# Asking for both halves of y together, and splitting the second up weights before the last copy, at the seam of a three-stage layer kernel

### Which function is being tuned?

```python
# layer 2, feed-forward: x is layer 2's normalised input
base_out = jnp.einsum('bsi,oi->bso', x, base_w) + base_b
delta = jnp.einsum('bse,bsr,eor->bso', combine, res_hidden, B)
x3 = residual + base_out + delta * SCALING
# layer 3: y is a per-batch 64x64 mix of x3 over the channels, plus a bias
out = jnp.einsum('boi,bih->boh', agg_w, x) + agg_b[:, :, None]
logits = jnp.einsum('bsh,hn->bsn', y, gate_w)              # 8 experts, sum of the top 2 weighs the latent path
h = jax.nn.relu(jnp.einsum('bsh,hi->bsi', y, up_w)) ** 2   # 1024 -> 2048
shared_out = jnp.einsum('bsi,ih->bsh', h, down_w)          # 2048 -> 1024
```

### Which lines change?

The request for piece 1 moves up in GpSimd's order, to directly behind the request for piece 0, ahead of the low part of tile 14's y. Its wait for the stores of tile 14 is dropped; the wait that is left (`y3_stored` at 32*(NT//2+1)) covers the stores of tiles 0 to 7, all 1024 tokens of both pieces. ScalarE's copy of the second up block into its high part moves from the start of the last stage to ahead of the copy of the last tile's y, with a wait for the last product of the stage (`o_mm`).

```diff
@@ -1162,12 +1162,10 @@
                 pool.wait_ge(base_mm, NT)
                 pool.wait_ge(y3_stored, 32 * (NT // 2 + 1))
                 first["y"](pool, 0)
+                first["y"](pool, 1)
             if has[2]:
                 pool.wait_ge(y3_hi, s - 1)
                 pool.tensor_tensor(y3s[1][:], y3[:], y3s[0][:].bitcast(F32), ALU.subtract).then_inc(y3_lo, 1)
-            if isinstance(s, int) and s == NT:
-                pool.wait_ge(y3_stored, 32 * NT)
-                first["y"](pool, 1)
             if has[1]:
 
                 pool.wait_ge(x3_made, 2 * s)
@@ -1229,6 +1227,8 @@
             if isinstance(s, int) and s == NT + 1:
                 act.wait_ge(base_mm, NT)
                 first["up_hi"](act, 0)
+                act.wait_ge(o_mm, 2 * NT + 4)
+                first["up_hi"](act, 1)
             if has[2]:
                 act.wait_ge(y3_made, 2 * (s - 1))
                 act.wait_ge(y3_stored, 32 * (s - 1))
@@ -1548,8 +1548,6 @@
 
         def load(T):
             act.dma_start(x3b[:, T % 2, :], tile_of(SC["x3b"], T)).then_inc(x3b_loaded[T % 2], 16)
-
-        first_up_hi(act, 1)
 
         def norm(half):
```

### Where does the old version spend its time?

The page is one execution under the profiler, slowest core; times in us unless marked ns, Lnnn a source line. Parts: engine busy times, 40 slices in busy tenths (PEclk is TensorE's granted clock), DMA queues, the critical chain, the costliest instruction groups (busy, mean ns, idle before and its releaser), DMA issues.

```text
span 1846.4 us, 22240 instructions
## 1 busy us (share of the span) xinstructions
PE 1736.7 (94%) x8396; PEld 1412.8 (77%) x8396; DVE 823.8 (45%) x1453; ACT 459.5 (25%) x694; POOL 340.0 (18%) x186
## 2 busy tenths in 40 slices
PE   7899847989899999999899999999999999999997
PEld 3578736878678888888668888888777888888876
DVE  4256578986524433443323333333272333333326
ACT  2344323423311111111132222221123222222212
POOL 1000011234223333333221111111201111111110
PEclk9899969999899999999999999999999999999999
DMA  8277323557533323323651111111292111111114
GB/s 309 97 189 191 119 70 132 176 190 266 165 98 117 94 89 113 105 95 95 186 184 56 57 46 45 45 45 46 89 339 73 46 46 46 45 45 45 46 58 160
DMA packets 126803, 205.80 MB, mean 111 GB/s; under 512 B 14436, under 2 KB 82092, under 8 KB 126124
## 3 DMA queue, kind: packets, MB, share of 16 engines
q1 hardware_dynamic: 109428, 154.21, 26.5%
q0 software_dynamic: 11264, 27.27, 4.6%
q10 hardware_dynamic: 6048, 23.46, 3.9%
HBM read 143.01 MB, written 61.89 MB: 111 GB/s over the span
## 4 chain that ended last, share of the span: by engine, by line
PE 72%; DVE 7%; DMA 5%; issue 1%; SPq 1%; ACT 1%; POOL 0%; DVEq 0%; ACTq 0%
PE pd L1411 24%; PE pu L1411 23%; PE l_po L1411 18%; PE pf L1411 2%; PE l_py L1385 1%; PE l_pr L1369 1%; DMA scratch_x<-l_x 1%; DVE row_peak L836 1%; DMA l_base_lo<-scratch_y_lo 1%; DVE y1T L861 1%; DMA X<-scratch_x 1%; SPq L446 1%; DMA scratch_y_lo<-y_out_lo 1%; PE l_pc L1335 1%; DVE z_lo L876 1%
## 5 line engine op out<-in xcount | busy, mean ns | idle before, releaser
L1411 PE MATMUL pd<-down_hi,hid_hi 128*128 128x512 f32 x640 | 250.0, 391 | 2.9 <-issue 2.9
L1411 PE MATMUL pu<-l_base_hi,up_hi 128*128 128x512 f32 x640 | 251.0, 392 | 0.0
L1411 PE MATMUL pu<-l_base_lo,up_hi 128*128 128x512 f32 x640 | 250.8, 392 | 0.0
L1411 PE MATMUL pu<-l_base_hi,up_lo 128*128 128x512 f32 x640 | 250.8, 392 | 0.0
L1411 PE MATMUL pd<-down_hi,hid_lo 128*128 128x512 f32 x640 | 249.6, 390 | 0.0
L1411 PE MATMUL pd<-down_lo,hid_hi 128*128 128x512 f32 x640 | 249.3, 390 | 0.0
L1534 POOL TENSOR_TENSOR down_lo<-raw,down_hi 128x1024 fp32r<-128x1024 f32 x40 | 100.5, 2512 | 710.1 <-ACT down_hi L1547 710.1
L1699 DVE TENSOR_TENSOR hid_lo<-hidden,hid_hi 128x512 fp32r<-128x512 f32 x64 | 44.8, 700 | 401.4 <-ACT hid_hi L1608 401.4
L1639 DVE TENSOR_TENSOR acc<-pd,acc 128x512 f32<-128x512 f32 x224 | 143.9, 685 | 56.2 <-PE pd L1411 53.4
L1602 ACT ACTIVATE hidden<-pu 128x512 f32<-128x512 f32 x64 | 38.3, 598 | 469.7 <-PE pu L1411 469.7
L1411 PEld LDWEIGHTS pd<-down_hi,hid_hi 128*128 128x128 f32 x640 | 120.1, 188 | 29.2 <-issue 3.7
(11 more groups left out here) (244 smaller groups left out, 2853.1 us busy)
## 6 DMA issues: line engine op xcount, KB each, us to landing
X<-scratch_x SPq DMA_DIRECT2D x256, 64.0 KB, 2.6
l_x<-scratch_x SPq DMA_DIRECT2D x32, 512.0 KB, 4.3
raw<-in_up SPq DMA_DIRECT2D x32, 512.0 KB, 3.5
raw<-in_down SPq DMA_DIRECT2D x32, 512.0 KB, 4.1
x_in<-in_x SPq DMA_DIRECT2D x16, 512.0 KB, 4.2
scratch_x<-x_in SPq DMA_DIRECT2D x16, 512.0 KB, 3.7
scratch_x<-l_x SPq DMA_DIRECT2D x16, 512.0 KB, 5.6
scratch_y2T<-y2T SPq DMA_DIRECT2D x16, 512.0 KB, 3.0
```

The lines of the kernel that those rows point to most:

```text
L1411: mm = pe.matmul(out, lhs[a], rhs[b], start=first and n == 0, stop=last and n == len(pairs) - 1)
```

### How long did it take before?

| | |
|---|---|
| median of 3 runs | 1849.39 us (1847.98 to 1849.57) |
| the profiled execution's own time | 1848.27 us |
| its span in the trace | 1846.4 us |
| PE busy | 1736.7 us (94%) |
| DVE / ACT / POOL busy | 823.8 / 459.5 / 340.0 us |
| DMA | 205.80 MB, 111 GB/s over the span |
| granted PE clock, mean | 0.973 |

### What did the forecast say?

PE was taken as the bound around the seam, where it waits for y. Removing 2.28 us of wait and about 1.5 us of slow clock gives 3.8 us, 3.2 us after deductions: 1846.2 us, range 1844.3 to 1849.3 us.

### What happened to the run time?

Change in run time: -0.36%.

| | before | after |
|---|---|---|
| median of 11 runs | 1851.36 us (1847.98 to 1853.92) | 1843.72 us (1840.32 to 1847.59) |
| ratio, 95% interval | | 0.9964 (0.9954 to 0.9974) |
| span of the profiled execution | 1846.4 us | 1843.9 us |
| PE busy | 1736.7 us | 1736.0 us |
| PE waiting for y | 6.1 us (3.83 + 2.28) | 3.5 us |

The change makes the kernel faster: 0.36% of 1851.36 us is 6.7 us, with 4.8 to 8.5 us by the interval. (The median of before was 1849.39 us over its first three runs and is 1851.36 us over eleven. The quotient of the two medians, 0.9959, lies within the interval too.)

What follows compares the result with a forecast made beforehand.

Steps and rivals of the forecast that it cites:

- The second wait is a matter of when the request goes out: PE's 2.28 us wait for y's second piece at the seam comes from requesting it only after tile 14's low part is stored.
- The pieces go through the queue one after the other, and the first isn't delayed: Loads of y: with both pieces queued at about 900 us, the second directly follows the first, which lands at 917.4 us.
- The rival that gave 1858 us: Both y pieces share the queue, the first lands some 12 us later and PE idles that long; no separate chance given.
- Piece 1 takes 17 to 19 us behind piece 0 and lands just before it is needed: Second y load: lands between 934.5 and 936.5 us, just before PE finishes the first piece at 936.74 us.
- The sum: 2.28 us of wait and 1.5 us of half clock behind it, less 0.6 us for new collisions, 3.2 us in all: PE at the seam: idle time and seven slow matmuls go, together 3.8 us; 3.2 us are left after deductions.
- The collisions that 0.6 us was taken off for: GpSimd's earlier residual-sum store competing with the first piece, and little slack for ScalarE and the first down weights.
- The first wait stays: PE's wait for the first piece of y at the seam, 3.83 us, remains.
- Its half-clock matmuls stay: The slow matmuls that go with PE's first wait for y remain; no size given.
- The early split only guards the product that uses it: Earlier split of the second up weights is off the path and only guards the up product using them.

### Why was the prediction right in its direction, and too small in its gain?

The main cause of the outcome: the second half of y (piece 1), asked for only when tile 14's store had finished, landed 40.7 us behind the first request for y and so set the end of the last stage's opening, which is the time from that request to the turn of the gate (the small transposes ahead of up product 3). Asked for early it lands at 32.7 us, ahead of TensorE, which is then bound by its own work. The opening is 53.57 us before and 47.95 us after in the two traces, and from there to the end the kernel takes 894.6 us in both. The mean opening of the four traces that have an early request and the early split of the second up weights (two of the change, and two of a kernel that sends the request 5.7 us behind the first) is 47.85 us, against 53.7 us as the mean of the two that have the late request. The difference of 5.9 us is 0.9968 of 1851.4 us; measured were 0.9964 (0.9954 to 0.9974) and, in a second set of runs, 0.9971 (0.9958 to 0.9985).

The forecast was 1846.2 us, 3.2 us less than the 1849.39 us it started from, with 1844.3 us as the lower end of its range. The median of the changed kernel is 1843.72 us, 0.6 us below that end. The interval of the ratio, set on 1849.39 us, gives 1840.9 to 1844.6 us and reaches only 0.3 us into the range. The direction was right; the size wasn't, as the measured gain is 6.7 us (4.8 to 8.5).

- *The second wait is a matter of when the request goes out.* Right. With only the split moved the ratio was 1.0002; with the request sent 5.7 us behind the first one, by dropping its wait for the store, and the split moved too, it was 0.9966.
- *The pieces go through the queue one after the other, and the first isn't delayed.* Right: piece 0's low part landed 17.9 us after its issue, against 18.2 us before. The rival that gave 1858 us, both pieces sharing the queue, is refuted by this.
- *Piece 1 takes 17 to 19 us behind piece 0 and lands just before it is needed.* Too slow: it landed 32.7 us behind the first request and piece 0 at 902.28 + 17.9 = 920.2 us, 18.8 us behind it, so it took 13.9 us. The 19.18 us of before held other traffic too: from the second request to the landing, 918.9 to 939.0 us, the DMA engines moved 292 GB/s or 5.9 MB, and piece 1 is 4.2 MB of them. After, between the two landings, they moved 330 GB/s or 4.6 MB. This margin is what let TensorE profit when it came to piece 1 sooner than in the trace of before: with the request sent 5.7 us behind the first one it came to it at 35.4 us, 2.7 us behind the landing.
- *The sum: 2.28 us of wait and 1.5 us of half clock behind it, less 0.6 us for new collisions, 3.2 us in all.* This is the step that failed, in its size. Both terms were there (2.28 us, and 1.59 us for the half clock). But the wait was taken for the whole that piece 1's late landing cost, and it was only what was left of it. The 13 matmuls at half clock (1.2 GHz, 0.43 us apart) behind the first wait cost TensorE about 2.5 us of its own (the first gate product took 8.09 us with them, and 5.55 us without one in the run with only the split moved), and before they cost the kernel nothing, as they were passed in front of a load that hadn't landed. In the same run the wait for piece 1 was 5.58 us; the opening was no shorter for it, 53.90 us. With the early request that time counts: in two traces of the kernel that sends the request 5.7 us behind the first one, the opening was 46.62 us with no such matmul and 48.97 us with 14. From the late landing to TensorE's own pace the gain is thus 4.6 to 7.3 us by the run (53.57 less 48.97, 53.90 less 46.62), and the 3.8 us that the two terms came to was below the least of these.
- *The collisions that 0.6 us was taken off for* did not come. The first down weights were there 41.5 us behind the first request, against 44.6 us before, and no wait of TensorE for them shows up to 1000 us in the trace of after.
- *The first wait stays.* Right: 3.53 us against 3.83 us. *Its half-clock matmuls stay* missed: 13 before, 7 after. But this number varies by itself (0 and 14 in two traces of one kernel), so it is chance and not an effect of the change.
- *The early split only guards the product that uses it.* Right, and the guard is worth something. Tile 14's store takes 21 instead of 13.9 us beside the longer queue of loads, ScalarE's copy of the last y waits for it, and with the split left behind that copy the second up block was ready only 32.3 and 32.4 us behind the first request: in one trace TensorE waited 2.19 us for it, in the other it came to the block just as it was ready, behind 13 half-clock matmuls, and the opening took 49.14 and 49.31 us. That is a cap of 53.7 - 49.2 = 4.5 us on the gain, or 0.9976; the kernel with only the request moved measured 0.9978 (0.9968 to 0.9988). That interval overlaps the one of the whole change in the same set, 0.9971 (0.9958 to 0.9985), so it is the traces and not the ratios that show what the guard does.

Faster by over 0.2% had been given less of a chance (0.36) than no difference (0.55). Read as the distance between the load's landing and TensorE's own pace, every gain from 4.6 us on is over 0.2%, which is 3.7 us.

### What carries over to other kernels?

A wait in one trace is not the price of a late load: here the load landed 40.7 and 41.1 us behind the first request whatever TensorE did, and what ran slowly ahead of it (the half-clock matmuls) hid in front of it. So price an earlier load by the path that is left once it is gone, with what varies on that path taken at both ends. When a request is moved ahead of other traffic, follow that traffic too: the store that got slower held ScalarE, and without the early split this cost TensorE 2.19 us in one of two traces. And a wait that covers more than the data it reads, here a store of tile 14 for a load of tiles 4 to 7, is worth looking for.

### What did the runs show of the hardware that was not expected?

- The number of matmuls at half clock (1.2 GHz) behind an idle time of 3.1 to 3.8 us was 13, 7, 13, 0, 0, 8, 0 and 14 in eight traces, and 0 and 14 in two traces of one kernel, with waits of 3.45 and 3.12 us, and 13 and 0 in two traces of another, with waits of 3.52 and 3.50 us. It can't be put down to a change from one trace. By the Trainium skill, "TensorE: Matmul & The Clock Gate", Part 1: The HAM clock gate, the count of half-clock matmuls that a kernel starts with varies between runs of the same kernel; these pairs show such a spread behind an idle time in mid-kernel.
- The first request for y went out at 898.26 to 909.11 us of the span over the traces, 10.9 us apart, with no change ahead of it. From the turn of the gate to the end it was 894.5 to 894.6 us in six traces and 893.0 us in two. The difference of two single spans would have told nothing about an effect of 6 us; the opening, taken from a landmark at the seam, showed it in every pair of traces.
- VectorE's split of 128x1024 took 1.2 us alone, 2.58 or 3.35 us with one operation of GpSimd of some 2.4 us beside it (its subtraction or its residual sum, 128x1024), and 5.81 us with both beside it, one after the other.
